# Batch 1's q behind tile 1's scores, tile 1's groups in another order, and batch 2's norm later

## What was changed

Batch 1's q product goes behind tile 1's scores, into a bank of the rotation, and VectorE makes both of its halves (ScalarE made the high one). Tiles 0 and 1 take the maximum of their last 577 columns in two pieces. Tile 1's transposed groups come third, fourth, first, second, on TensorE and ScalarE. Batch 2's norm statistics go on VectorE behind tile 1's low halves, its norm on GpSimd behind the low half of batch 0's context, and its transposes and q product on TensorE later among the values.

```diff
+        def groups_of(t):
+            return [*range(SPLIT_G, NG), *range(SPLIT_G)] if t == 1 else range(NG)
...
-        slots = [probs_slot(0, g) for g in range(NG)]
+        slots = [("q", 1)] + [probs_slot(0, g) for g in range(NG)]
         for b in range(1, B + 1):
-            slots += [probs_slot(2 * b - 1, g) for g in range(NG)]
+            slots += [probs_slot(2 * b - 1, g) for g in groups_of(2 * b - 1)]
...
+                if b == 1:
+                    slots += tile + [("xn1T", b + 1), ("q", b + 1)]
...
 # GpSimd
             context_high(0)
-            ln1(2)
             context_low(0)
             router_halves()
+            ln1(2)
...
 # ScalarE
             nc.scalar.activation(xn1T[:, :], batch1_xn1T_ps, ACT.Copy).then_inc(xn1T_batch1_ready, 1)
-            act.wait_ge(q_batch1, 1)
-            nc.scalar.activation(q_hi[:, 1, :], batch1_q_ps, ACT.Identity, bias=q_bias[:, 0:1]).then_inc(q_rounded, 1)
             exp_pieces(0, first_exped)
...
-                for g in range(NG):
+                for g in groups_of(2 * b - 1):
                     take_probsT(2 * b - 1, g)
                 exps(2 * b)
...
                 if b + 1 < B:
+                    if b == 1:
+                        take_xn1T(b + 1)
                     take_q(b + 1)
...
 # VectorE
+                dve.wait_ge(third_scored, t + 1)
+                nc.vector.tensor_reduce(row_max[:, t, 2:3], columns(SPLIT_A, SPLIT_A + REST), AXX, ALU.max).then_inc(dve_step, 1)
                 dve.wait_ge(scored, 2 * t + 2)
-                nc.vector.tensor_reduce(row_max[:, t, 2:3], columns(SPLIT_A, KC), AXX, ALU.max).then_inc(dve_step, 1)
+                nc.vector.tensor_reduce(row_max[:, t, 3:4], columns(SPLIT_A + REST, KC), AXX, ALU.max).then_inc(dve_step, 1)
...
             max_pieces(0, first_scored)
-            dve.wait_ge(q_rounded, 2)
-            nc.vector.scalar_tensor_tensor(q_lo[:, 1, :], batch1_q_ps, q_bias[:, 0:1], q_hi[:, 1, :].bitcast(F32), ALU.add,
-                                           ALU.subtract).then_inc(q_split, 1)
             max_pieces(1, second_scored)
-            ln1_stats(2)
+            dve.wait_ge(q_bias_ready, 1)
+            dve.wait_ge(filled, place[("q", 1)] + 1)
+            nc.vector.tensor_scalar(q_hi[:, 1, :], bank(("q", 1))[:, 0:S], q_bias[:, 0:1], None, ALU.add).then_inc(q_rounded, 1)
+            q_low(1)
             probs_both(0, 0)
             probs_both(0, 1)
...
                 for g in range(SPLIT_G):
                     probs_low(2 * b - 1, g)
+                if b == 1:
+                    ln1_stats(2)
...
 # TensorE
-            batch1_q()
             for i in range(4):
                 second_score(i)
+            batch1_q()
             for g in range(NG):
                 fill_probsT(0, g)
             score(2, 0)
...
-                fill_probsT(2 * b - 1, 0)
-                if b == 1:
-                    score(2 * b, 1)
-                fill_probsT(2 * b - 1, 1)
-                if b >= 2:
-                    score(2 * b, 0)
-                fill_probsT(2 * b - 1, 2)
-                fill_probsT(2 * b - 1, 3)
+                order = groups_of(2 * b - 1)
+                fill_probsT(2 * b - 1, order[0])
+                fill_probsT(2 * b - 1, order[1])
+                score(2 * b, 1 if b == 1 else 0)
+                fill_probsT(2 * b - 1, order[2])
+                fill_probsT(2 * b - 1, order[3])
...
-                if nxt:
+                if nxt and b >= 2:
                     fill_xn1T(b + 1)
                 score(2 * b + 1, 0)
...
                 score(2 * b + 1, 1)
-                value_run(v, 6, 12)
+                if b == 1:
+                    fill_xn1T(b + 1)
+                value_run(v, 6, 9)
+                if b == 1:
+                    fill_q(b + 1)
+                value_run(v, 9, 12)
```

More of the change, by code:

```diff
@@ L114, in xattn_moe_program @@
         rw_high = sb("rw_high", [P, 2 * E], F32R)
-        row_max = sb("row_max", [P, NT, 3])
+        row_max = sb("row_max", [P, NT, 4])
         neg_max = sb("neg_max", [P, NT])
@@ L177, in xattn_moe_program @@
         q_ps = [scores[:, 3 * BANK:3 * BANK + P], scores[:, BANK:BANK + P]]
-        batch1_xn1T_ps, batch1_q_ps = scores[:, 2 * BANK:2 * BANK + S], scores[:, 3 * BANK:3 * BANK + S]
+        batch1_xn1T_ps = scores[:, 2 * BANK:2 * BANK + S]
         a_ps = [scores[:, 0:HT], scores[:, 512:512 + HT]]
@@ L189, in xattn_moe_program @@
         xn1T_made, xn1T_first_ready, xn1T_second_ready = sem("xn1T_made"), sem("xn1T_first_ready"), sem("xn1T_second_ready")
-        q_made, xn1T_batch1, xn1T_batch1_ready, q_batch1 = sem("q_made"), sem("xn1T_batch1"), sem("xn1T_batch1_ready"), sem("q_batch1")
+        q_made, xn1T_batch1, xn1T_batch1_ready = sem("q_made"), sem("xn1T_batch1"), sem("xn1T_batch1_ready")
         router_ready = sem("router_ready")
-        second_scored, second_exped = sem("second_scored"), sem("second_exped")
+        second_scored, second_exped, third_scored = sem("second_scored"), sem("second_exped"), sem("third_scored")
         ctx_loaded = [(sem(f"ctx_first{b}"), sem(f"ctx_rest{b}")) for b in range(B)]
@@ L254, in xattn_moe_program @@
                 tile = [probs_slot(2 * b, g) for g in range(NG)]
-                if b + 1 < B:
+                if b == 1:
+                    slots += tile + [("xn1T", b + 1), ("q", b + 1)]
+                elif b + 1 < B:
                     slots += tile[:2] + [("xn1T", b + 1)] + tile[2:] + [("q", b + 1)]
@@ L561, in exp_half @@
                     if t >= 2:
-                        act.wait_ge(filled, place[probs_slot(t - 2, NG - 1)] + 1)
+                        act.wait_ge(filled, place[probs_slot(t - 2, groups_of(t - 2)[-1])] + 1)
                 lo, hi = ((0, SPLIT_A), (SPLIT_A, KC))[h]
@@ L631, in _ @@
                     take_probsT(2 * b, g)
-                    if g == 1 and b + 1 < B:
+                    if g == 1 and b == 2:
                         take_xn1T(b + 1)
@@ L770, in max_pieces @@
                 nc.vector.tensor_reduce(row_max[:, t, 1:2], columns(BANK, SPLIT_A), AXX, ALU.max).then_inc(dve_step, 1)
+                dve.wait_ge(third_scored, t + 1)
+                nc.vector.tensor_reduce(row_max[:, t, 2:3], columns(SPLIT_A, SPLIT_A + REST), AXX, ALU.max).then_inc(dve_step, 1)
                 dve.wait_ge(scored, 2 * t + 2)
-                nc.vector.tensor_reduce(row_max[:, t, 2:3], columns(SPLIT_A, KC), AXX, ALU.max).then_inc(dve_step, 1)
-                steps[0] += 2
+                nc.vector.tensor_reduce(row_max[:, t, 3:4], columns(SPLIT_A + REST, KC), AXX, ALU.max).then_inc(dve_step, 1)
+                steps[0] += 3
                 dve.wait_ge(dve_step, steps[0])
@@ L1136, in first_score @@
                     ins.then_inc(first_scored, 1)
-                elif i in (1, 3):
+                elif i == 2:
+                    ins.then_inc(third_scored, 1)
+                else:
                     ins.then_inc(scored, 1)
@@ L1143, in second_score @@
                     pe.wait_ge(q_rounded, 1)
-                if i == 3:
-                    pe.wait_ge(q_split, 1)
+                if i == 2:
+                    pe.wait_ge(xn1T_batch1_ready, 1)
                 ins = nc.tensor.matmul(score_columns(c0, c1), q_whole[:, P:2 * P], whole_columns(c0, c1), start=True, stop=True)
@@ L1281, in batch1_q @@
             def batch1_q():
+                open_slot(("q", 1))
                 pe.wait_ge(xn1T_batch1_ready, 1)
-                nc.tensor.matmul(batch1_q_ps, qk_w[:, :], xn1T[:, :], start=True, stop=True).then_inc(q_batch1, 1)
+                nc.tensor.matmul(bank(("q", 1))[:, 0:S], qk_w[:, :], xn1T[:, :], start=True, stop=True).then_inc(filled, 1)
             warm(WARM)
```

## What the kernel has to compute

```python
# attention: k = v = ctx (4, 1601, 128), q = layernorm(x) (4, 256, 128)
kp = k @ Wk.T;  vp = v @ Wv.T + bv;  qp = q @ Wq.T + bq
probs = softmax(qp @ kp.T / sqrt(128))
x = x + (probs @ vp) @ Wo.T + bo
# experts
xf = layernorm(x).reshape(1024, 128)
gates = top 2 of softmax(xf @ router_w + router_b), normalised
h = silu(xf @ w1[e]) * (xf @ w3[e])          # F = 512
x = x + sum over e of gates[:, e] * (h @ w2[e])
```

## Baseline

| | |
|---|---|
| median of 3 runs | 142.02 us (141.09 to 142.17) |
| the profiled execution | 141.08 us, span 139.3 us |
| TensorE matmul busy | 134.3 us, 96% of the span |
| VectorE, ScalarE, GpSimd busy | 93.7, 82.4, 95.7 us |
| TensorE's share of the chain of waits | 93% |
| granted TensorE clock | full in all 40 slices |

### Profiler output for the unedited kernel

The page is one execution under the profiler, slowest core; times in us unless marked ns, Lnnn a source line. Parts: engine busy times, 40 slices in busy tenths (PEclk is TensorE's granted clock), DMA queues, the critical chain, the costliest instruction groups (busy, mean ns, idle before and its releaser), DMA issues.

```text
span 139.3 us, 2333 instructions
## 1 busy us (share of the span) xinstructions
PE 134.3 (96%) x758; PEld 114.2 (82%) x758; DVE 93.7 (67%) x222; ACT 82.4 (59%) x170; POOL 95.7 (69%) x88
## 2 busy tenths in 40 slices
PE   7999879999999999999999999999999999999992
PEld 7866668898989899978987888888878888888992
DVE  0858994667993868337866687997845657286652
ACT  3227875765587557896156848855466355654650
POOL 2529997969469958597866755688767566656560
PEclk9999999999999999999999999999999999999999
DMA  4899498248100310340000732000006202000002
GB/s 130 252 365 396 136 361 314 62 187 250 67 0 0 88 62 0 93 138 2 0 0 7 242 135 75 2 0 0 0 7 209 94 0 75 0 0 5 0 0 75
DMA packets 7811, 13.34 MB, mean 96 GB/s; under 512 B 724, under 2 KB 4344, under 8 KB 7544
## 3 DMA queue, kind: packets, MB, share of 16 engines
q1 hardware_dynamic: 7656, 13.07, 28.0%
q10 hardware_dynamic: 144, 0.13, 0.3%
HBM read 12.66 MB, written 0.54 MB: 95 GB/s over the span
## 4 chain that ended last, share of the span: by engine, by line
PE 93%; ACT 2%; issue 2%; DVE 1%
PE scores L1097 11%; PE scores L1099 11%; PE scores L1098 11%; PE side L1122 7%; PE side L1097 7%; PE side L1099 7%; PE side L1098 7%; PE side L1200 7%; PE scores L1172 3%; PE side L1264 3%; PE scores L1173 3%; PE scores L1177 3%; PE side L1134 2%; PE scores L1146 2%; PE side L1211 1%
## 5 line engine op out<-in xcount | busy, mean ns | idle before, releaser
L505 POOL TENSOR_TENSOR probsT_lo<-probs,probsT_hi 128x512 fp32r<-128x512 f32 x20 | 25.7, 1283 | 14.0 <-ACT probsT_hi L660 14.0
L1097 PE MATMUL scores<-xn2T_hi,w_hi 128*128 128x512 f32 (+1 forms) x64 | 25.4, 397 | 0.0
L1099 PE MATMUL scores<-xn2T_hi,w_lo 128*128 128x512 f32 (+1 forms) x64 | 24.4, 382 | 0.0
L1098 PE MATMUL scores<-xn2T_lo,w_hi 128*128 128x512 f32 (+1 forms) x64 | 24.4, 381 | 0.0
L992 DVE TENSOR_TENSOR probs<-scores,probs 128x512 f32<-128x512 f32 x20 | 13.8, 691 | 12.4 <-ACT probs L654 7.0
L660 ACT ACTIVATE probsT_hi<-probs 128x512 fp32r<-128x512 f32 x20 | 12.7, 634 | 15.6 <-DVE probs L992 15.6
L505 POOL TENSOR_TENSOR probsT_lo<-ctx_sb,probsT_hi 128x512 fp32r<-128x512 f32 x10 | 13.4, 1341 | 8.5 <-ACT probsT_hi L660 8.5
L654 ACT ACTIVATE probs<-scores 128x512 f32<-128x512 f32 x31 | 18.1, 588 | 0.9 <-PE scores L1099 0.8
L565 ACT ACTIVATE probs<-scores,neg_max 128x577 f32<-128x577 f32 (+1 forms) x13 | 11.8, 910 | 4.6 <-DVE neg_max L761 4.6
L801 DVE TENSOR_TENSOR probsT_lo<-side,probsT_hi 128x512 fp32r<-128x512 f32 x14 | 9.0, 684 | 8.0 <-ACT probsT_hi L530 8.0
L1122 PE MATMUL side<-ident,probs 128*128 128x128 f32 (+1 forms) x104 | 14.0, 273 | 0.3 <-DVE probsT_lo L801 0.3
(11 more groups left out here) (181 smaller groups left out, 330.9 us busy)
## 6 DMA issues: line engine op xcount, KB each, us to landing
w_raw<-in_w_dram SPq DMA_DIRECT2D x12, 256.0 KB, 3.3
ctx_sb<-in_ctx_dram SPq DMA_DIRECT2D x4, 512.0 KB, 7.2
ctx_sb<-gates_scratch SPq DMA_DIRECT2D x2, 1024.0 KB, 4.8
ctxT_raw<-in_ctxT_dram SPq DMA_DIRECT2D x3, 512.0 KB, 4.0
ctx_sb<-in_ctx_dram SPq DMA_DIRECT2D x4, 256.0 KB
ctxT_raw<-in_ctxT_dram SPq DMA_DIRECT2D x3, 289.0 KB, 4.4
x<-in_ctxT_dram SPq DMA_DIRECT2D x2, 256.0 KB, 4.4
out_dram<-x_sb SPq DMA_DIRECT2D x4, 128.0 KB, 1.7
```

Source lines behind the costliest of these rows:

```text
L505: nc.gpsimd.tensor_tensor(h_lo[:, n % 3, :], h_f[n % 3], h_hi[:, n % 3, :].bitcast(F32), ALU.subtract).then_inc(hl_done, 1)
L1097: nc.tensor.matmul(dst, lhs_hi, rhs_hi, start=first, stop=False)
L1098: nc.tensor.matmul(dst, lhs_hi, rhs_lo, start=False, stop=False)
L1099: return nc.tensor.matmul(dst, lhs_lo, rhs_hi, start=False, stop=last)
```

## On the chip

The kernel now needs 2.0% more time.

The changed kernel takes 144.43 us (median of 6 runs, 143.99 to 144.88) where the kernel before takes 141.93 us (6 runs, 141.09 to 142.17): a ratio of 1.0204, 95% interval 1.0176 to 1.0231. It is slower by about 2%.

A forecast was written before the change was run, and what follows sets the result against it. TensorE was taken to bound the kernel; of 1.26 us idle time about 0.45 us of gain stays, GpSimd's later queue takes most, net -0.35 to +0.35 us. Leaning to a small gain: 141.7 us, range 140.7 to 142.5.

The forecast's parts named there:

- GpSimd's delay: At batch 1's context on GpSimd: its low half, ready at 36.38 us, slips to 37.1 to 37.8.
- a wait of TensorE: At batch 1's split chunks: TensorE waits 0.8 us if GpSimd's queue slips by the full 1.4 us and more.
- The front of the change: Ahead of tile 2's scores and batch 0's values: 1.26 us of TensorE idle time addressed, about 0.45 us stay.
- GpSimd's queue: Batch 2's late norm delays batch 1's low context to 37.1 to 37.8 us; TensorE comes at 37.0; net -0.35 to +0.35.
- the key halves to shrink: On GpSimd behind batch 2's norm: the longer 3.90 us can shrink elsewhere, hence the lean to a small gain.
- TensorE run on without gaps: Behind batch 1's split chunks: TensorE meets no further gaps, with the net there between -0.35 and +0.35 us.
- The strongest way to the slower side: GpSimd's queue slips by 1.4 us and more, TensorE waits 0.8 us at batch 1's split chunks: 142.5 us.

## Looking back

### Why the prediction was wrong

The forecast was 141.7 us, nearly no change, with a range up to 142.5; measured were 144.43 against 141.93. Two steps failed: GpSimd's delay was sized too small, and a wait of TensorE was priced without the half clock behind it.

**The main cause.** Moving batch 2's norm statistics behind tile 1's low halves on VectorE left GpSimd idle for 4.17 us; its low half of batch 1's context came at 39.50 us, 1.6 us after TensorE had nothing else to do, TensorE waited 1.77 us, and its granted clock then fell to 0.50 for some 3.4 us. With only the statistics moved ahead of tile 2's maxima and all else left as changed, the kernel took 140.55 us against 141.37 before (0.9956); with the late norm put alone into the kernel before, it took 143.05 against 141.37 (1.0121).

**The front of the change: right, and sized too small.** The prediction let TensorE's two idle times of 0.48 and 0.78 us ahead of tile 2's scores and batch 0's values go, a new wait of 0.3 to 0.4 us come at the reused bank, another 0.3 us be handed back at tile 3's exponentials, and 0.45 us stay. The trace shows both gone, the new wait at 0.47 us, a lead of 1 us at the values, 0.33 us of waiting for tile 3's exponentials, and 0.70 us left at batch 1's split chunks. The kernel with only the statistics moved forward ends 0.97 us earlier than before, counted from the first score.

**GpSimd's queue: the mechanism right, the term too small.** The prediction had the low context slip from 36.38 us to between 37.1 and 37.8, TensorE come at 37.0, and a wait of 0.1 to 0.8 us that cancels the gain. The changed kernel's trace reaches its first score 1.13 us later, ahead of all that was changed; with 1.13 us taken off its times, the low context slipped to 38.37, by 1.99 us, and TensorE came at 36.75. A part of this stood in the prediction's own terms: statistics at 22.0, about 0.9 us for the power and the gap behind it, and 1.58 us, less 1 us of idle time, give a slip of 1.5 us, to 37.9; most of the forecast span needed the key halves to shrink. The statistics ended at 21.9 us on that scale, as forecast. But the power behind them took 1.09 us where the rows of before have 0.70 to 0.72; the key halves stayed at 3.78 us, where before had 3.90; of 14.36 us from their start to the end of the low context only 0.8 us was made up (13.54); and the low context itself took 2.66 us, not 2.36, beside VectorE's casts. So TensorE began the split chunks 1.07 us later than before, where the prediction had between 0.35 us earlier and 0.35 us later.

**The half clock: missing.** The prediction priced a wait as its own length. In the kernel as changed, the granted clock was 0.50 from 41 to 44 us, behind the wait. With products of constants put into the wait, so that TensorE was not idle, the low context came as late, the clock stayed full, and the trace was 1.49 us shorter from the first score on: the larger part of the 2.57 us that the change cost by that measure. The size rests on one trace of each; the ratios to the kernel before, 1.0148 (1.0075 to 1.0221) and 1.0204 (1.0176 to 1.0231), are too close to tell it. The Trainium skill (TensorE: Matmul & The Clock Gate, HAM oscillation) says that a wait for transferred data can throttle TensorE, so that the work behind it starts cold. The trace agrees here, with a wait for GpSimd (0.50 in 41 to 44 us); an equal wait of 1.77 us in another kernel of this study left the clock at 1.00.

**The second way: missing.** The prediction had TensorE run on without gaps behind the split chunks. With the late norm alone in the kernel before, TensorE waited 0.55 us for the low context and then 0.27 us for a bank that VectorE reads only behind its two casts of batch 3's keys. With GpSimd's 2.40 us sum of x and the output bias moved behind the low context, the wait for it was gone, yet the kernel still took 143.13 us against 142.07: TensorE waited 1.77 us for that bank. The casts took 3.94 us there, and 1.11 us in the kernel with the norm put back, where GpSimd was at work for only the first 0.18 us of them. But VectorE also needs the moved sum before it can read the bank, and the sum ended only 0.32 us ahead of the casts; so this run doesn't tell how much of the 1.77 us comes of the late queue. The strongest way to the slower side that the prediction named, GpSimd slipping by more, was the right one, but its price of 142.5 us had 0.8 us of wait where 1.77 came, and lacked the clock.

### What to carry to other kernels

When a small step moves to a later place on one engine, follow the engine that waits for it to the end of its queue: the slack at the first reader (here TensorE's product with batch 2's norm, which met no wait) says nothing about work queued behind it, of which the low context had 1.07 us of slack. Price a new wait of TensorE not by its length alone, but with the half clock that may follow, here 1.5 us on top of 1.1. After shortening one wait, look for a second behind it, of the same origin or made by the move itself.

### What the hardware showed beside that

- VectorE's cast of 128 x 578 keys took 0.45 us at its shortest and 2.60 us beside GpSimd's low context. In three kernels (as changed, with the sum moved, with the wait filled) the casts ended 0.32 us behind the GpSimd operation next to them (39.82 and 39.50, 39.28 and 38.96, 39.61 and 39.29); there that operation had begun between the starts of the two casts. In the four others it had begun ahead of both, and they ended 0.92 or 0.93 us behind it (37.30 and 36.38 before, 36.89 and 35.97 with the statistics moved forward, 39.28 and 38.36 with the late norm alone, 37.71 and 36.78 with the norm put back), although they took from 1.11 to 3.22 us. No run isolated it: that the cast waits for GpSimd is read from these seven pairs of numbers. The Trainium skill (SBUF — State Buffer, Who interferes with whom) says that the port pair which GpSimd and VectorE share is locked by one of them at a time; these fixed distances agree.
- A wait of 1.77 us brought the half clock in the changed kernel (0.985 to 0.988 as the mean of every run), and one of the same length did not in the kernel with the sum moved (0.999 or 1.0), where it came three products and eight transposes later. What tells the two apart stays open.
- Eight products of constants from about 4.1 to 4.6 us on took between 1.14 and 2.05 us in the seven traces, at a granted clock of 1.00 in the records of all, while the first score moved by up to 1.13 us. The twelve such products ahead of them took 2.90 us in every trace (0.24 us each), and the last four ahead of the first score 0.56 (0.14 each): what moves is when a product falls from the one length to the other. Its cause stays open; it lies ahead of all that was changed.
